# The first graph loaded in two halves around the first adjacency chunk, with seven warm products for eleven

## What was changed

The first graph is loaded by two transfers, one for each feature half. The first goes ahead of the adjacency's chunk 0, the second behind it; both write the same places as the one transfer did. VectorE splits the halves one at a time, with the rest of adjacency chunk 0 between them. TensorE takes the six products of chunk 0 half by half, each behind its own operands, and in chunks 1 to 3 all three products of one half ahead of those of the other. The warm products are seven instead of eleven, and the zeroing of their tile stands ahead of that of `zero`. All products that count are the same, 24 in this stage.

```diff
-WARM_PRODUCTS = 11
+WARM_PRODUCTS = 7
...
+        first_half_landed = sem("first_half_landed")
...
-            load_x(0, 0)
-            for c in range(C):
+            def load_adjacency(c):
                 sp.dma_start(adj_raw[:, c, :], adj_dram[:, c, :]).then_inc(adj_landed[c], 16)
+
+            def load_first_x(k, landed):
+                part = slice(k * (C * D // K), (k + 1) * (C * D // K))
+                sp.dma_start(x_all[:, 0, part], x[0, :, part]).then_inc(landed, 16)
+
+            load_first_x(0, first_half_landed)
+            load_adjacency(0)
+            load_first_x(1, x_landed[0])
+            for c in range(1, C):
+                load_adjacency(c)
...
             def first_aggregation():
 
+                pe.wait_ge(hn_head_ready, 2)
+                pe.wait_ge(adj_head_ready, 1)
+                aggregate(0, 0, hn_head, adj_head, first=True)
+                pe.wait_ge(hn_rest_ready, 2)
+                aggregate(0, 0, hn_rest, adj_head)
+                pe.wait_ge(adj_rest_ready, 1)
+                aggregate(0, 0, hn_head, adj_rest)
+
                 pe.wait_ge(hn_head_ready, 4)
-                for c in range(C):
+                aggregate(1, 0, hn_head, adj_head, first=True)
+                aggregate(1, 0, hn_head, adj_rest)
+                pe.wait_ge(hn_rest_ready, 4)
+                aggregate(1, 0, hn_rest, adj_head)
+
+                for c in range(1, C):
                     pe.wait_ge(adj_head_ready, c + 1)
                     for k in range(K):
-                        aggregate(k, c, hn_head, adj_head, first=c == 0)
-                    if c == 0:
-
-                        pe.wait_ge(hn_rest_ready, 4)
-                    for k in range(K):
+                        aggregate(k, c, hn_head, adj_head)
                         aggregate(k, c, hn_rest, adj_head)
-                    pe.wait_ge(adj_rest_ready, c + 1)
-                    for k in range(K):
+                        if k == 0:
+                            pe.wait_ge(adj_rest_ready, c + 1)
                         last = aggregate(k, c, hn_head, adj_rest, last=c == C - 1)
...
+            def first_x_head(k):
+                nc.vector.tensor_scalar(plain_nodes(hn_head, k), node_rows(rows(0, 0), k, slice(0, C)), 1.0, None, ALU.mult
+                                        ).then_inc(hn_head_ready, 2)
+
+            def first_x_rest(k):
+
+                dve.wait_ge(hn_head_ready, 2 * k + 2)
+                rest(plain_nodes(hn_rest, k), node_rows(rows(0, 0), k, slice(0, C)), plain_nodes(hn_head, k)
+                     ).then_inc(hn_rest_ready, 2)
...
+            nc.vector.memset(a_head[:, 0, :].bitcast(mybir.dt.uint32), 0).then_inc(warm_ready, 1)
             nc.vector.memset(zero[:, :], 0.0).then_inc(zero_ready, 1)
-            nc.vector.memset(a_head[:, 0, :].bitcast(mybir.dt.uint32), 0).then_inc(warm_ready, 1)
-            x_head(0, 0)
-            x_rest(0, 0)
-            for c in range(C):
+
+            dve.wait_ge(first_half_landed, 16)
+            first_x_head(0)
+            first_x_rest(0)
+            adjacency_rest(0)
+            dve.wait_ge(x_landed[0], 16)
+            first_x_head(1)
+            first_x_rest(1)
+            for c in range(1, C):
                 adjacency_rest(c)
```

## The computation

```python
h = x                                        # x: 16 x 512 x 256, adj: 512 x 512, all float32
for _ in range(3):
    a_in = einsum('nm,bmd->bnd', adj, h)
    a_out = einsum('nm,bmd->bnd', adj, h)
    av = concatenate([a_in, a_out], axis=-1)
    z = sigmoid(lin(av, w3_w, w3_b) + lin(h, u3_w, u3_b))
    r = sigmoid(lin(av, w4_w, w4_b) + lin(h, u3_w, u3_b))
    hv = tanh(lin(av, w5_w, w5_b) + lin(r * h, u5_w, u5_b))
    h = (1.0 - z) * h + z * hv
out = layernorm(x + h)                       # eps 1e-5, over the 256 features
```

## The kernel as it stood

| | before |
|---|---|
| time, median of 3 | 913.47 us |
| the profiled execution's own time | 913.5 us |
| its span | 911.6 us |
| TensorE matmul busy | 904.8 us (99%) |
| VectorE busy | 778.4 us (85%) |
| ScalarE busy | 541.8 us (59%) |
| share of TensorE on the chain that ended last | 99% |
| mean DMA rate | 86 GB/s |

### One profiled run, no edit

How to read it: one execution, slowest core, us unless ns; L and a number is a source line. 1 busy time by engine, 2 the same in 40 slices (tenths; PEclk the granted TensorE clock), 3 DMA queues, 4 the chain that set the end, 5 groups by cost and what they waited for, 6 DMA issues and landing times.

```text
span 911.6 us, 15393 instructions
## 1 busy us (share of the span) xinstructions
PE 904.8 (99%) x4915; PEld 788.5 (86%) x4915; DVE 778.4 (85%) x1594; ACT 541.8 (59%) x1042; POOL 28.4 (3%) x40
## 2 busy tenths in 40 slices
PE   9999999999999999999999999999999999999997
PEld 7888888888888888888888888888888888888886
DVE  7988689887898888988889788898888888888887
ACT  5565566656665566656665566656665566556654
POOL 0000000000000000000000000000000000000001
PEclk9999999999999999999999999999999999999999
DMA  6222112322123221331213311133122421221213
GB/s 230 93 93 81 58 47 93 116 93 70 47 92 126 81 69 46 113 118 69 69 46 126 127 46 69 65 118 116 46 69 79 129 92 46 87 74 48 70 47 116
DMA packets 78251, 77.98 MB, mean 86 GB/s; under 512 B 8592, under 2 KB 56720, under 8 KB 78224
## 3 DMA queue, kind: packets, MB, share of 16 engines
q1 hardware_dynamic: 78224, 77.63, 25.5%
HBM read 44.57 MB, written 33.03 MB: 85 GB/s over the span
## 4 chain that ended last, share of the span: by engine, by line
PE 99%; DVE 0%; DVEq 0%; issue 0%
PE ps_r L487 14%; PE ps_v L393 9%; PE ps_v L394 9%; PE ps_v L395 9%; PE ps_r L394 9%; PE ps_r L393 9%; PE ps_r L395 9%; PE ps_agg L440 7%; PE ps_agg L447 7%; PE ps_agg L442 7%; PE ps_agg L399 1%; PE ps_x L447 1%; PE ps_x L442 1%; PE ps_x L440 1%; PE ps_r L499 1%; PE ps_v L618 1%
## 5 line engine op out<-in xcount | busy, mean ns | idle before, releaser
L736 ACT ACTIVATE z<-ps_r,bias 128x512 f32<-128x512 f32 x96 | 66.3, 690 | 148.0 <-PE ps_r L395 147.8
L393 PE MATMUL ps_r<-a_head,w_head 128*128 128x512 f32 x376 | 146.3, 389 | 0.0
L394 PE MATMUL ps_r<-a_rest,w_head 128*128 128x512 f32 x376 | 146.3, 389 | 0.0
L395 PE MATMUL ps_r<-a_head,w_rest 128*128 128x512 f32 x376 | 146.3, 389 | 0.0
L440 PE MATMUL ps_agg<-adj_head,hn_head 128*128 128x256 f32 x552 | 144.6, 284 | 0.0
L442 PE MATMUL ps_agg<-adj_rest,hn_head 128*128 128x256 f32 x552 | 143.0, 281 | 0.0
L447 PE MATMUL ps_agg<-adj_head,hn_rest 128*128 128x256 f32 x552 | 110.9, 283 | 0.0
L442 PEld LDWEIGHTS ps_agg<-adj_rest,hn_head 128*128 128x128 f32 x552 | 104.8, 190 | 1.8
L440 PEld LDWEIGHTS ps_agg<-adj_head,hn_head 128*128 128x128 f32 x552 | 104.0, 188 | 1.8
L685 ACT COPY rh<-ps_agg 128x256 f32<-128x256 f32 x184 | 68.8, 374 | 52.3 <-PE ps_agg L447 49.6
L787 ACT ACTIVATE r<-ps_r,bias 128x512 f32<-128x512 f32 x96 | 66.2, 690 | 40.1 <-PE ps_r L395 39.6
(11 more groups left out here) (142 smaller groups left out, 1944.3 us busy)
## 6 DMA issues: line engine op xcount, KB each, us to landing
bounce<-v SPq DMA_DIRECT2D x94, 256.0 KB, 2.0
hn<-bounce SPq DMA_DIRECT2D x256, 64.0 KB, 2.0
x_all<-in_x SPq DMA_DIRECT2D x16, 512.0 KB, 3.4
xt<-in_x_t SPq DMA_DIRECT2D x16, 512.0 KB, 4.3
hn_ended<-bounce SPq DMA_DIRECT2D x120, 64.0 KB, 2.0
out<-x_all SPq DMA_DIRECT2D x15, 512.0 KB, 2.7
x_all<-in_w_t SPq DMA_DIRECT2D x3, 512.0 KB, 7.1
x_all<-in_adj_t SPq DMA_DIRECT2D x4, 256.0 KB, 4.5
```

Of the source, the lines that this page charges most:

```text
L393: nc.tensor.matmul(acc, lhs_head, rhs_head, start=first, stop=False, skip_group_check=joins)
L394: nc.tensor.matmul(acc, lhs_head, rhs_rest, start=False, stop=False, skip_group_check=joins)
L395: return nc.tensor.matmul(acc, lhs_rest, rhs_head, start=False, stop=last, skip_group_check=joins)
L736: nc.scalar.activation(z[:, o, :], ps_r[:, o, :], ACT.Sigmoid, bias=bias[:, 0, o:o + 1]).then_inc(z_ready, 1)
```

## Expected

TensorE, busy for 99% of the span and on the chain that ends last, was taken to bound the kernel. About 1.0 us gained at the start, counted as 913.5 less 0.9, gave 912.6 us, range 911.6 to 913.9.

## Measured

The kernel needs nearly the same time, 0.18% more.

The changed kernel takes 915.00 us (median, 914.10 to 916.28) beside 913.48 us before (913.02 to 914.79): ratio 1.0018, 95% interval 1.0011 to 1.0024. It is 1.5 us slower, where 0.9 us faster was forecast. The profiled execution took 914.83 us, its span is 912.9 us; before, 913.5 and 911.6 us.

The account below looks back on a forecast made before the run.

Parts of the forecast that it names:

- Nothing in the steady part changes.: After the start, the rest of the kernel was taken to keep its time: 913.5 less 0.9 is 912.6 us.
- The gain of 1.0 us at the start: In the first microseconds, adjacency chunk 1's first product would start near 7.1 us instead of 8.07, about 1.0 us gained.
- the second adjacency chunk's head: At the start, VectorE's next chunk head, written between 6.08 and about 6.7 us, would be ready when chunk 1 needs it.
- the first product: At the start, TensorE's first adjacency product would start near 4.9 us; before, its first weights load at 5.94.
- the end of the first chunk's six products: At the start, VectorE's splits (0.64, 0.38, 0.64 us) pace these products to about 6.6 us; chunk 1 starts near 7.1.
- The clock as the way to be slower: At the start, slow rate until about 9.3 us: some seven products cost 0.2 us more each, 914.0 us; no separate chance.
- the fast rate came after the 4.4 us of warm products: At TensorE's start, the fast rate was read as coming only after 4.4 us without a pause.
- The bound by the state products: State products at 12.16 us need an operand ready near 10.9, set by the transposed graph's landing; at most 1.3 us passes.

## Afterwards

### Why the prediction was wrong

**The main cause.** The change makes VectorE's program two instructions longer, by two waits (one from taking the graph by halves, one for the second landing), and that shifts where some of its later instructions are fetched. The kernel before with two one-column zeroings added in VectorE's idle time at the start, and nothing else, took 914.74 us beside 913.12 us (ratio 1.0017, interval 1.0008 to 1.0026); the change itself costs 1.0018. The changed kernel with two small instructions moved from VectorE to GpSimd took 913.51 us, 1.0004 of before (0.9995 to 1.0013). In the traces of all four kernels with the two instructions more, one packet of instructions moves while the last 256 KB store is under way and the store lands 3.2 us after its issue; in the four others it comes later and the store takes 2.3 us. That is 0.92 of the 1.33 us by which the profiled spans differ. Another fetch falls onto a 256 KB block store in the last pair, which takes 3.0 us instead of 2.0; the state's blocks come later, VectorE waits, TensorE waits in turn, and 0.27 us are lost. The other 0.14 us are 0.03 of the start, as far as it is left at the second unit, and 0.11 spread over the loop and the last units.

How the packet delays the store is seen in the packets' times. In each of the four traces with the late landing the last 4-byte packet of the store starts 0.79 to 0.82 us behind the fifteenth (912.05 behind 911.24 us in the changed kernel), behind three packets of 2 KB that start only when the packet of instructions is over; in the other four it starts at most 0.03 us behind. This reads as one of the sixteen shares of the store waiting behind the packet. The record does not name the engine of a packet, so that they share one is inferred.

**"Nothing in the steady part changes."** This is the step that failed. The work of that part is indeed the same (TensorE 904.9 us beside 904.8), but the prediction took the same work to mean the same time, also for the end. With a stake of 1 us at the start, 0.9 us behind the last store was enough to turn the sign, once the start had given nothing.

**The gain of 1.0 us at the start.** It did not come. The term that was mis-sized is the second adjacency chunk's head, taken to stay at 6.08 us. It began at 7.12. The added transfer puts the chunk's issue 0.47 us later, and from issue to landing it took 4.97 instead of 4.40 us; with the graph in one transfer again the head began at 6.29. So the first product was 1.2 us earlier, as forecast, but the chunk's first product came 0.3 us earlier instead of 1.0. A smaller part is the end of the first chunk's six products, forecast for about 7.1 us with VectorE setting the pace. The last of them started at 7.34, and the last four started 0.38 to 0.43 us apart at TensorE's slow rate, without a wait between them; with the graph in one transfer the second chunk's first product ran at 7.59, a gain of 0.5 us though its head had been early enough. The transposed graph's head also began later in the changed kernel, at 10.45 instead of 9.60 us, and at the state products it was 0.14 us behind.

The single executions scatter: the state products start at 12.16, 12.30 and 11.75 us in the three kernels with the start of before, at 12.30, 12.53 and 12.62 us in the three with the split and seven warm products (in the second of these the last two chunks also come as one transfer), at 11.96 us with the split and eleven, and at 11.68 us with the graph in one transfer and the rest of the change. So the split with seven warm products shows no gain in any of its traces; whether it is slower than the start of before, and whether eleven warm products or the new order without the split have a gain, is not shown by one execution each.

**The clock as the way to be slower.** The prediction's rival was that the pause behind seven warm products keeps TensorE at its slow rate until about 9.3 us. It was the wrong rival. Weight loads were still slow (330 ns) at 6.96 us and fast (190 ns) at 7.79 us in the changed kernel, where the products paused for 0.3 us behind the seven warm ones and the weight loads for 1.0 us; before, the first two adjacency products at 6.36 us still lay 0.4 us apart and from 7.15 us they lay 0.23 apart. In these two executions the fast rate came at nearly the same time. The changed kernel with eleven warm products took 914.77 us, no clear difference. The prediction's reading that the fast rate came after the 4.4 us of warm products was also off: the slow rate outlasted the warm products. The Trainium skill says under "TensorE: Matmul & The Clock Gate", Part 1, that the moment of the rise varies from run to run; the traces agree, since TensorE's products lay 0.23 us apart from 6.28 us on in the kernel with the two zeroings, which has the same warm products and loads as the one before, and from 7.15 us in that one.

**The bound by the state products.** That at most 1.3 us of a gain could pass them was never reached, since no such gain came. It took the transposed graph's landing as fixed, and with the split its head began 0.85 us later.

**What stays open.** With the graph in one transfer and the rest of the change, the kernel took 914.90 us although its profiled execution (913.57 us) shows the last store at 2.3 us and only the block store delayed. VectorE's program is one instruction longer there. Perhaps the fetch falls onto the last store in its slower executions; no trace of one was had. The two added zeroings cost 1.6 us in the median, while the profiled spans differ by 0.9 us; the rest was not traced to an event. The run with two instructions moved off VectorE leaves up to 1.2 us of a remaining loss open by its interval.

### What to carry to other kernels

Before an engine's prologue is edited for a gain of a tenth of a per cent, compare the length of every engine's program: an added wait is an instruction, and it can move later instruction fetches (here three, by 1.6 to 3.3 us). When a small change has the wrong sign, mark the units in both traces and look for the step in the lag; then add or take away idle instructions on the engine in question, which separates the placing of code from the change. Here the same two instructions gave the whole loss without the change. At a start where transfers are in one queue, splitting one pulls its own half forward and pushes everything behind it back, so work out the landing of every later chunk anew.

### What the runs showed of the hardware

- A packet of instructions beside a 256 KB store goes with a landing about 0.9 to 1.0 us later (2.3 to 3.2 us in four traces of eight, 2.0 to 3.0 us in five), the same in every trace that has it. At the last store one of the sixteen closing packets comes 0.8 us behind the others, though the packet of instructions takes only 0.31 us itself. Two instructions of under 0.1 us each moved the kernel by 1.6 us of 913.
- The Trainium skill says under "Runtime: NRT & Kernel Launch", section "Instruction fetch mechanics", that an engine fetches its program in blocks through a DMA queue while it runs, and that this is mostly hidden. This case agrees in the loop, where nearly all units of before and after are 18.64 to 18.68 us apart (one of before takes 18.86, which was not traced), and differs at the end, where one fetch cost 0.9 us.
- Transfers from the same queue gave the second chunk between 6.05 and 6.4 us where the graph came whole, and between 6.8 and 7.4 us where it came in halves, over four executions each.
